# Regrouping the weight folding of a two-layer attention and expert kernel, with another order of its loads

**Trace summary.** How to read it: one execution, slowest core, us unless ns; L and a number is a source line. 1 busy time by engine, 2 the same in 40 slices (tenths; PEclk the granted TensorE clock), 3 DMA queues, 4 the chain that set the end, 5 groups by cost and what they waited for, 6 DMA issues and landing times.

```text
span 479.2 us, 8710 instructions
## 1 busy us (share of the span) xinstructions
PE 422.6 (88%) x2940; PEld 302.5 (63%) x2940; DVE 353.1 (74%) x858; ACT 273.9 (57%) x683; POOL 157.0 (33%) x282
## 2 busy tenths in 40 slices
PE   5879988138999989999999999999999989889974
PEld 2466767133666655666777777777777757666743
DVE  3999997306777734999777878778887784658775
ACT  3456451114777740248666766667666675557872
POOL 4987553240000007454334433344433440101100
PEclk9999899659999999999999999999999999999998
DMA  7984187971111002700000000000000000000001
GB/s 201 309 228 133 39 313 249 359 249 45 45 46 37 28 28 78 273 3 0 1 0 3 1 1 0 2 1 1 1 2 0 1 0 3 1 0 1 22 31 38
DMA packets 32651, 33.23 MB, mean 69 GB/s; under 512 B 10592, under 2 KB 27488, under 8 KB 32352
## 3 DMA queue, kind: packets, MB, share of 16 engines
q1 hardware_dynamic: 31840, 30.59, 20.0%
q0 software_dynamic: 768, 2.10, 1.4%
HBM read 27.96 MB, written 4.72 MB: 68 GB/s over the span
## 4 chain that ended last, share of the span: by engine, by line
PE 75%; DVE 10%; ACT 6%; DMA 5%; issue 2%; POOL 1%; SPq 0%; ACTq 0%; DVEq 0%; POOLq 0%
PE psum L1341 16%; PE psum L1272 8%; PE psum L1364 6%; PE psum L1353 6%; PE psum L1410 6%; PE psum L1386 6%; PE psum L1374 5%; DMA big<-in_L_ffn_down_w_dram 4%; PE psum L1122 3%; PE psum L1274 3%; PE psum L1480 2%; PE psum L1108 2%; DVE big L952 2%; PE psum L1491 1%; DVE ln_sb L969 1%
## 5 line engine op out<-in xcount | busy, mean ns | idle before, releaser
L1341 PE MATMUL psum<-lnT,a_all 128*128 128x256 f32 x384 | 91.1, 387 | 1.0 <-ACT lnT L608 0.7
L1341 PEld LDWEIGHTS psum<-lnT,a_all 128*128 128x128 f32 x384 | 70.4, 190 | 21.1 <-issue 11.5
L952 DVE TENSOR_TENSOR big<-psum,rope_sb 128x768 f32<-128x768 f32 x64 | 58.2, 952 | 33.9 <-PE psum L1341 33.8
L417 POOL TENSOR_TENSOR big<-big 64x512 f32<-64x512 f32 x31 | 39.2, 1266 | 114.9 <-DVE big L952 114.9
L625 ACT ACTIVATE ln_sb<-psum,nmax 128x256 f32<-128x256 f32 x128 | 60.2, 481 | 19.8 <-DVE nmax L960 19.8
L969 DVE TENSOR_SCALAR ln_sb<-ln_sb,rsum 128x256 f32<-128x256 f32 x128 | 62.7, 550 | 1.1
L637 ACT COPY big<-psum 128x512 f32<-128x512 f32 x64 | 34.4, 589 | 45.0 <-PE psum L1374 45.0
L960 DVE TENSOR_REDUCE nmax<-psum 128x2 f32<-128x512 f32 x64 | 41.2, 686 | 7.6 <-PE psum L1364 7.4
L418 POOL TENSOR_TENSOR big<-big 64x512 f32<-64x512 f32 x31 | 39.6, 1277 | 1.8
L547 ACT COPY ln<-big 128x1024 f32 x21 | 21.9, 1047 | 27.6 <-DMA big<-in_L_ffn_down_w_dram 16.7
L1272 PE MATMUL psum<-wst,lnT 128*32 128x512 f32 x120 | 36.1, 593 | 0.6 <-DVE wst L862 0.2
(11 more groups left out here) (215 smaller groups left out, 926.5 us busy)
## 6 DMA issues: line engine op xcount, KB each, us to landing
big<-in_L_ffn_gate_w_dram SPq DMA_DIRECT2D x1, 4096.0 KB, 15.6
big<-in_L_ffn_up_w_dram SPq DMA_DIRECT2D x1, 4096.0 KB, 15.5
big<-in_L_ffn_down_w_dram SPq DMA_DIRECT2D x2, 2048.0 KB, 17.5
big<-in_L_xattn_Wq_dram SPq DMA_DIRECT2D x1, 2048.0 KB, 13.3
big<-in_L_xattn_Wo_dram SPq DMA_DIRECT2D x1, 2048.0 KB, 10.0
big<-in_L_xattn_w_kc_q_dram SPq DMA_DIRECT2D x1, 1536.0 KB, 17.7
moe_in<-zero SPq DMA_DIRECT2D x1, 1280.0 KB, 6.5
ln_sb<-moe_in SPq DMA_DIRECT2D x10, 128.0 KB, 2.1
```

What stands on the lines that cost most here:

```text
L952: ins = dve.tensor_tensor(prod[:, s % 2, at, :], q, rope_sb[:, k], ALU.mult)
L1341: mm = pe.matmul(ps[bank + j // 2][:, (j % 2) * N:(j % 2 + 1) * N], a_all[:, p, c, at:at + P], lnT[:, c, b * N:(b + 1) * N], start=(c == 0 ...
```

**Timings so far.**

| what | value |
|---|---|
| time, median of 3 | 480.82 us (478.89 to 482.53) |
| the profiled execution | 481.02 us, span 479.2 us |
| busy share PE / DVE / ACT / POOL | 88% / 74% / 57% / 33% |
| 12 to 72 us: PE, DVE busy, granted clock | 51.17 us, 57.72 us, 0.97 |
| 92 to 110 us: PE, DVE busy, granted clock, DMA share | 5.70 us, 2.54 us, 0.56, 0.82 |
| DVE waiting for the summed masks (L790 for L1192) | 3.9 us in 3 waits, the longest 2.1 us |
| issue of gate, up, first and second half of down | 56.90, 74.14, 78.06, 86.48 us |
| PE's and ACT's wait for the down weights | 15.5 us and 16.7 us, ending at 104.16 and 104.86 |
| the last 19 us: PE busy, granted clock | 10.25 us, 0.91 |

**Computes.**

```python
def layer(x, ctx):                       # x (4, 256, 256), ctx (4, 256, 64)
    # block 1: similarity attention; ctx gives the adjacency
    sim = (ctx @ Wq.T) @ (ctx @ Wk.T).T / 16      # summed over 4 heads
    mask = sim >= top_k(sim, 76)[..., -1:]
    A = sigmoid(sim) * mask
    A = (A + A.swapaxes(-1, -2)) * 0.5
    x = x + (1 - g) * layernorm(x) + g * A        # g = sigmoid(gamma)
    # block 2: one of 8 experts for each token
    h = layernorm(x)
    route = sigmoid(h @ router)
    e = argmax(route)
    x = x + route[e] * ((silu(h @ gate[e]) * (h @ up[e])) @ down[e])
    # block 3: attention with 16 heads on a latent context
    q = rope((layernorm(x) @ Wq1.T).heads @ w_kc_q)
    kv = rope(ctx)
    s = (q @ W_qr) @ (kv @ W_kr).T
    x = x + ((softmax(s) @ kv) @ w_kc_kv.T) @ Wo.T
    # block 4: gated projection with weights in {-1, 0, 1} and rounded activations
    return x + qlinear(silu(qlinear(layernorm(x), wg)) * qlinear(layernorm(x), wu), wd)
```

**Change tried.** The weights are folded in three bunches: all heads of `a_all` after batch 0, all pairs of `m_all` after batch 1, all pairs of `fold` after batch 2, each with the transposes one pair ahead. Gate weights are loaded when all heads are done, six experts of up when `m_all` is done and the other two when `fold`'s transposes are, down as before. The rotation tables for the queries are issued ahead of the expert weights instead of behind them. TensorE, ScalarE and VectorE wait for down only at their first down projection or staging. `x` is loaded by ScalarE's queue in four parts, and the raw weights wait for its last part; the statistics of the last batch are taken after the first batch's top-k. TensorE transposes the context of one batch ahead instead of all at first. In the last block the down projection of the last tile but one comes before the last tile's transposes, behind ten matmuls without use that fill a wait.

```diff
@@ -40,8 +40,7 @@
 LOWEST = -3.0e38
 
 
-HEADS_OF = (range(0, 6), range(6, 11), range(11, HEADS), ())
-PAIRS_OF = ((), (0, 1, 2), (3, 4, 5, 6), (7,))
+HEADS_OF = ((), range(HEADS), (), ())
 
 
 def program(nc, x, ctx, w0q, w0k, gamma, router, gate_w, up_w, down_w, w1q, kcq, kckv, wqr, wkr, wo,
@@ -189,7 +188,7 @@
         psb = [ps[i].bitcast(BF16) for i in range(8)]
 
 
-        names = """x_in0 x_in1 ctx_in w0_in gam_in router_in rope_k_in wkr_in w1q_in kcq_in wo_in kckv_in
+        names = """x_in0 x_in1 x_in2 x_in3 ctx_in w0_in gam_in router_in rope_k_in wkr_in w1q_in kcq_in wo_in kckv_in
             gate_in up_in down_in zero_out ident_ok masks_ok kvr_ok ctxT_ps ctxT_ok g_ps g_ok uT_ps uT_ok
             sim_ps sim_ok sig_ok kvrT_ps kvrT_ok a_ps a_ok wkr_zero wrT_ps wrT_ok fold_ps fold_ok woT_ps woT_ok m_ps m_ok
             gam_ok adj_ok asum_ps stat_ok base_ok x1_ok stat1_ok rstd_ok ln_ok
@@ -246,23 +245,20 @@
 
         @block.sync
         def _(sp):
-            sp.dma_start(w0q_sb[:, :], w0q).then_inc(S["w0_in"], 16)
-            sp.dma_start(w0k_sb[:, :], w0k).then_inc(S["w0_in"], 16)
             sp.dma_start(ctx_sb, ctx.rearrange("b (h p) d -> p (b h) d", p=P)).then_inc(S["ctx_in"], 16)
-            for h in range(2):
-                sp.dma_start(x_sb[:, 4 * h:4 * h + 4, :], x_v[:, 4 * h:4 * h + 4, :]).then_inc(S[f"x_in{h}"], 16)
             sp.dma_start(krope[:, :, :, :], rope_k.rearrange("k (t p) j -> p k t j", p=P)).then_inc(S["rope_k_in"], 16)
             sp.dma_start(gam[:, 0:1], gamma.to_broadcast([P, 1])).then_inc(S["gam_in"], 16)
+            sp.wait_ge(S[f"x_in{B - 1}"], 16)
             sp.dma_start(w1q_sb, w1q.rearrange("(h k) m -> k h m", k=HK)).then_inc(S["w1q_in"], 16)
             sp.dma_start(kcq_sb, kcq.rearrange("h k q -> k h q")).then_inc(S["kcq_in"], 16)
 
+            sp.dma_start(router_sb[:, :, :], router.rearrange("(c p) e -> p c e", p=P)).then_inc(S["router_in"], 16)
+            sp.dma_start(wo_sb, wo.rearrange("(c p) n -> p c n", p=P)).then_inc(S["wo_in"], 16)
+            sp.dma_start(kckv_sb, kckv.rearrange("h k d -> k h d")).then_inc(S["kckv_in"], 16)
             sp.wait_ge(S["wkr_zero"], 1)
             for g, rows in enumerate((LO, HI)):
                 sp.dma_start(wkr_sb[rows, :, g * R:(g + 1) * R],
                              wkr.rearrange("(a g) c r -> g c a r", g=2)[g]).then_inc(S["wkr_in"], 16)
-            sp.dma_start(wo_sb, wo.rearrange("(c p) n -> p c n", p=P)).then_inc(S["wo_in"], 16)
-            sp.dma_start(kckv_sb, kckv.rearrange("h k d -> k h d")).then_inc(S["kckv_in"], 16)
-            sp.dma_start(router_sb[:, :, :], router.rearrange("(c p) e -> p c e", p=P)).then_inc(S["router_in"], 16)
 
 
             wqr_v = wqr.rearrange("(a g) q r -> g q a r", g=2)
@@ -276,23 +272,23 @@
             sp.dma_start(moe_in.rearrange("(s p) m -> p s m", p=P),
                          zero[:, :].unsqueeze(1).to_broadcast([P, SLOTS, D])).then_inc(S["zero_out"], 16)
 
-            sp.wait_ge(S["a_ok"], HEADS)
-            sp.dma_start(gate_sb, gate_w.rearrange("e (c p) i -> p e c i", p=P)).then_inc(S["gate_in"], 16)
-            sp.wait_ge(S["m_ok"], PAIRS)
-            sp.wait_ge(S["wrT_ps"], PAIRS)
-            sp.dma_start(up_sb, up_w.rearrange("e (c p) i -> p e c i", p=P)).then_inc(S["up_in"], 16)
-            for h, (name, count) in enumerate((("adj_ok", T), ("logit_ps", B))):
-                sp.wait_ge(S[name], count)
-                e = slice(h * E // 2, (h + 1) * E // 2)
-                sp.dma_start(down_sb[:, e], down_w[e].rearrange("e (c p) i -> p e c i", p=P)).then_inc(S["down_in"], 16)
-
-
 
             rope_v = rope_q.rearrange("k p (j n) -> p k j n", j=3)
             for chunk, row, j, at, count in ((0, 0, 0, 32, 64), (0, 64, 0, 0, 32), (0, 96, 1, 0, 32),
                                              (1, 0, 0, 0, 32), (1, 32, 1, 0, 32), (1, 64, 0, 32, 64),
                                              (2, 0, 1, 32, 64), (2, 64, 1, 32, 64)):
                 sp.dma_start(rope_sb[row:row + count, :, chunk, :], rope_v[at:at + count, :, j, :]).then_inc(S["rope_q_in"], 16)
+
+            sp.wait_ge(S["a_ok"], HEADS)
+            sp.dma_start(gate_sb, gate_w.rearrange("e (c p) i -> p e c i", p=P)).then_inc(S["gate_in"], 16)
+            for name, e in (("m_ok", slice(0, 6)), ("wrT_ps", slice(6, E))):
+                sp.wait_ge(S[name], PAIRS)
+                sp.dma_start(up_sb[:, e], up_w[e].rearrange("e (c p) i -> p e c i", p=P)).then_inc(S["up_in"], 16)
+            for h, (name, count) in enumerate((("adj_ok", T), ("logit_ps", B))):
+                sp.wait_ge(S[name], count)
+                e = slice(h * E // 2, (h + 1) * E // 2)
+                sp.dma_start(down_sb[:, e], down_w[e].rearrange("e (c p) i -> p e c i", p=P)).then_inc(S["down_in"], 16)
+
 
             sp.wait_ge(S["scat_mid"], 16)
             sp.wait_ge(S["scat_out"], 16 * (T - 1))
@@ -327,12 +323,11 @@
         @block.gpsimd
         def _(pool):
             n = [0]
-            pool.memset(lnT[:, 1, :], 0.0).then_inc(S["wkr_zero"], 1)
-
             for m, dt in ((ident, 0), (identb, 0)):
                 link(pool, "pool_step", n, pool.memset(m[:, :], 0.0))
                 pool.affine_select(out=m[:, :], in_=m[:, :], compare_op=ALU.not_equal, fill=1.0, base=0,
                                    pattern=[[-1, P]], channel_multiplier=1).then_inc(S["ident_ok"], 1)
+            pool.memset(lnT[:, 1, :], 0.0).then_inc(S["wkr_zero"], 1)
             pool.memset(neghalf[:, :], -0.5)
             pool.memset(ones[:, :], 1.0)
             pool.memset(onesb[:, :], 1.0)
@@ -448,16 +443,19 @@
                 act.wait_ge(S["ctxT_ps"], b + 1)
                 act.copy(ctxT[:, b * N:(b + 1) * N], ps[CTXT_BANK[b]][0:DC, 0:N]).then_inc(S["ctxT_ok"], 1)
 
+            act.dma_start(w0q_sb[:, :], w0q).then_inc(S["w0_in"], 16)
+            act.dma_start(w0k_sb[:, :], w0k).then_inc(S["w0_in"], 16)
+            for b in range(B):
+                act.dma_start(x_sb[:, 2 * b:2 * b + 2, :], x_v[:, 2 * b:2 * b + 2, :]).then_inc(S[f"x_in{b}"], 16)
+
+            context_T(0)
             act.wait_ge(S["g_ps"], 1)
             act.copy(g_sb[:, :], ps[2][0:DC, 0:DC]).then_inc(S["g_ok"], 1)
-            context_T(0)
-            context_T(1)
             for b in range(B):
                 act.wait_ge(S["uT_ps"], b + 1)
                 act.mul(uT[:, b * N:(b + 1) * N], ps[UT_BANK[b]][0:DC, 0:N], 1.0 / 16.0).then_inc(S["uT_ok"], 1)
-                if b == 0:
-                    context_T(2)
-                    context_T(3)
+                if b + 1 < B:
+                    context_T(b + 1)
                 for t in (2 * b, 2 * b + 1):
                     act.wait_ge(S["sim_ps"], t + 1)
                     act.copy(sim[:, t, :], ps[5 + t % 3][:, 0:N]).then_inc(S["sim_ok"], 1)
@@ -495,18 +493,22 @@
                         act.copy(tiles.rearrange("p c (f q) -> p c f q", f=3)[:, :, 0:3:2, 64:P], w[:, :, :, 32:QH])
                         act.copy(tiles[:, :, 0:64].rearrange("p c (f q) -> p c f q", f=2), w[:, :, :, 0:32])\
                            .then_inc(S["a_ok"], 1)
-                for a in PAIRS_OF[b]:
-                    act.wait_ge(S["wrT_ps"], a + 1)
-                    if a >= 2:
-                        act.wait_ge(S["fold_ps"], a - 1)
-                    act.copy(wrT[:, a % 2, :], ps[3][:, 0:3 * P]).then_inc(S["wrT_ok"], 1)
-                    act.wait_ge(S["woT_ps"], a + 1)
-                    act.copy(woT_sb[:, a % 2], ps[5 + a % 2][:, :].rearrange("p (h m) -> p h m", h=2)).then_inc(S["woT_ok"], 1)
-                    act.wait_ge(S["fold_ps"], a + 1)
-                    act.copy(fold[:, a].rearrange("p j n -> p (j n)"), ps[4][:, 0:2 * P]).then_inc(S["fold_ok"], 1)
-                    for i in ([a - 1] if a else []) + ([a] if a == PAIRS - 1 else []):
-                        act.wait_ge(S["m_ps"], i + 1)
-                        act.copy(m_all[:, i, :], ps[7][:, 0:D]).then_inc(S["m_ok"], 1)
+                if b == 2:
+                    for a in range(PAIRS + 1):
+                        if a < PAIRS:
+                            act.wait_ge(S["woT_ps"], a + 1)
+                            act.copy(woT_sb[:, a % 2], ps[5 + a % 2][:, :].rearrange("p (h m) -> p h m", h=2)).then_inc(S["woT_ok"], 1)
+                        if a:
+                            act.wait_ge(S["m_ps"], a)
+                            act.copy(m_all[:, a - 1, :], ps[7][:, 0:D]).then_inc(S["m_ok"], 1)
+                if b == 3:
+                    for a in range(PAIRS + 1):
+                        if a < PAIRS:
+                            act.wait_ge(S["wrT_ps"], a + 1)
+                            act.copy(wrT[:, a % 2, :], ps[3][:, 0:3 * P]).then_inc(S["wrT_ok"], 1)
+                        if a:
+                            act.wait_ge(S["fold_ps"], a)
+                            act.copy(fold[:, a - 1].rearrange("p j n -> p (j n)"), ps[4][:, 0:2 * P]).then_inc(S["fold_ok"], 1)
                 if b:
```

(82 more changed lines are left out.)

**Estimate beforehand.** Up to the expert stage the kernel was taken as bound by VectorE, then by a fixed chain to the scatters. Start 3.0, scatters 2.6 and end 1.3 sum to 6.9 us from 480.8: 474.0 us, range 470.0 to 478.0.

**Outcome.** The kernel now needs 1.0% less time.

The changed kernel takes 476.12 us (median; 475.54 to 479.18) against 481.76 us before (478.89 to 483.43, measured beside it), a ratio of 0.990 (0.9868 to 0.9932); the two medians divided give 0.988, so ratios that differ by 0.002 are not told apart here. The profiled execution has a span of 473.6 us, 5.6 us less than the 479.2 before. The prediction was 474.0 us.

The account below looks back on a forecast made before the run.

Parts of the forecast that it names:

- the start: Up to the expert stage: earlier top-k and shorter VectorE waits for summed masks, together about 3 us.
- the scatters: Last scatter's issue to first load of sorted tokens: earlier weight loads take about 2.6 us from 5.45; issuing stays 9.1 us.
- the end: Last two down projections, 3.50 us: one runs during the last tile's rounding, filler may keep the clock up; about 1.3 us.
- top-k begin at 9.3: At the start: top-k near 9.3 instead of 12.07 us; of these 2.8 us the put-off moments take back 1.05.
- the waits for summed masks: VectorE before the expert stage: about 1.5 of 3.9 us goes, as TensorE has fewer waits inside its folding.
- TensorE's bunches with the filler behind them: Before the expert stage: TensorE's work, some 46 us before plus 3.84 us keeping busy, ends close to VectorE's; gain could shrink.
- the down weights' landing at 104: Ahead of the first sorted-token load at 106.69: down lands before that, so loading earlier isn't worth its 10 us.
- one projection run while the last tile was being rounded: At the end: one of both last down projections can overlap the last tile's rounding; with the filler about 1.3 us.
- The other outcome that the forecast named: Sixteen heads at slow rate, fold bunch and filler ending near 83, scatters 5 us later: about 482, or 486 us.

**Why the prediction was right in size, and which of its steps missed.**

The change made the kernel 5.6 us faster (481.76 to 476.12 us), and 474.0 had been forecast: 6.9 us, made of 3.0 at the start, 2.6 at the scatters and 1.3 at the end. The direction was right. Measured, the three terms are 0.65, 3.80 and 1.59 us, with 0.44 us given back elsewhere. The time is 2.1 us off, since the kernel before also measured 0.9 us above the 480.8 that the sum began from. That the gain came within 1.3 us of the forecast is luck in part: the start fell short by 2.35 us, and the scatters and the end gave 1.49 us more than forecast.

The main cause of the gain is that the tokens reach the experts sooner, because the expert weights are nearly all in when they are scattered: the last half of down, issued at about 86 us, lands near 94 instead of 104. From the first scatter to the first expert matmul the kernel took 18.73 us before and takes 14.93 now. With only the loads put back to about their old times and to their old order, it took 18.71 us again and the time was 478.22 us instead of 476.12. With the expert weights early and only the rotation tables last it took 15.10 us and 476.39. The first scatter of the run with late loads was 2 us earlier, so the time alone shows less than the 3.8 us.

**The start was mis-sized: 3.0 us forecast, 0.65 measured.** On VectorE the sum nearly came, from other parts. The forecast had top-k begin at 9.3 instead of 12.07 us; it began at 10.53, since `x` landed only 0.5 us earlier (7.31, before 7.82) and the rest of the 1.54 us are the put-off statistics, which cost 1.05 us again later. Of the waits for summed masks 1.5 us were to go; the two ahead of the last, 0.87 and 0.92 us, went entirely. VectorE's last mask was done at 75.43 us instead of 78.03, 2.60 us earlier. What missed is the step that TensorE's bunches with the filler behind them would end close to VectorE's masks. They ended at 77.79, and VectorE waited 4.15 us for the mask sum where it had waited 2.12. The prediction said that this could shrink the gain, but left it out of the sum. The kernel before shows how little room there was:

```profile
73.64 3.84 PE L1201 MATMUL psum<-ident 128*128 128x128 f32 x32
...
78.08 0.70 PE L1189 MATMUL psum<-big,ident 128*128 128x256 f32 x2 [0.61 <-DVE big L780]
```

TensorE's filler ended at 77.48 there and TensorE waited 0.61 us for VectorE's mask. As long as TensorE's own work does not end earlier, a faster VectorE can gain little more than that here, and in the changed kernel this work ended 0.3 us later. A part of that is a shift of TensorE's clock, seen in the timeline of the changed kernel:

```profile
61.96 1.06 PE L1207 MATMUL psum<-ident,big 128*128 128x128 f32 x4
62.81 0.63 PE L1146 MATMUL psum<-ident,big 128*128 128x128 f32 x2
...
69.82 0.68 PE L1155 MATMUL psum<-bufA 128*128 128x128 f32 x4 [0.23 <-ACT fold L511]
70.34 0.38 PE L1146 MATMUL psum<-ident,big 128*128 128x128 f32 x2
```

The same pair of transposes (L1146) takes 0.63 us at the head of the bunch and 0.38 later: it begins at half clock. Ahead of it TensorE had three short waits around the router's matmuls (0.55, 0.67 and 0.36 us), and the granted clock of 58 to 64 us is 0.80. In the run with the loads put back the same three waits were there and the clock stayed at 1.00, and the bunch ended at 71.97 instead of 74.05. Of these 2.08 us, 0.79 were there already at the mask sum of 45 us (44.70 and 45.49); from the mask sum at 60 us to the end of the bunch it is 12.37 us at full clock and 13.67 in the changed kernel, so the dip costs 1.3 us. With only the rotation tables moved behind down the clock stayed at 1.00 too, and the same stretch took 12.38 us.

Nor was the filler simply waste. Without the sixteen idle matmuls between the fold bunch and the last mask sum, this sum began 1.95 us earlier but ran at half rate, and VectorE had it 0.24 us earlier. With eight of them it kept its rate; one execution took 473.26 us at the same mean clock at which the changed kernel took 475.54 to 476.18, the other three took 475.00 to 475.55, and the one of them that was profiled lost 1.81 us in a later fold bunch. That about 2 us can be had here is thus likely and not shown.

**The scatters were mis-sized the other way: 2.6 us forecast, 3.80 measured, and one step was wrong.** The forecast took the busy queues' 5.45 us from the last scatter's issue to its landing and 2.8 us on idle ones. It came down to 2.47 us, so this part gave 2.98 us by the mechanism forecast. The DMA share of 95 to 100 us fell from 1.09 to 0.29. The Trainium skill, "DMA: Bandwidth & Descriptors", section "Issuing engines are not separate DMA queues", says that transfers started by the scalar, sync or gpsimd engine end up on the same 16 DMA engines and interleave there. The traces agree: GpSimd's eight scatters landed in a median of 5.9 us while SyncE's loads were in flight throughout, and in 2.4 us in the changed kernel, where these loads ended near 94 us.

The wrong step is that the down weights' landing at 104 did not matter, being ahead of the tokens. TensorE waited for them and then ran 5.48 us of idle matmuls, to 109.64, before it transposed the first tokens. These had been asked for at 106.69 and such a load lands in 2.1 us. The remaining 0.82 us of the term come from this: the tokens alone would have been there at about 108.8. In the kernel before with only the rotation tables moved ahead, the last scatter landed after 3.09 us instead of 5.45, and the time stayed (481.86 us beside 482.08), since TensorE's filler behind the down weights ran to 109.91. Both chains had to be shortened, and the change did both.

**The end came in size, 1.3 us forecast and 1.59 measured,** but not for the reason put first. The forecast let one projection run while the last tile was being rounded, and called the filler something that may help. With the new order and without the ten idle matmuls, the stretch takes 5.57 us, as long as before (5.63); with them 4.04. The granted clock of 468 to 471 us is 0.50 without them, 1.00 in the changed kernel from 467 on, and the two last projections take 1.47 and 1.89 us instead of 1.05 each. So the new order by itself is worth 0.06 us, and it is the filler that makes the gain. Whether the order is needed beside it is open, as the filler with the old order was not run; before the change the two projections took 3.50 us, and at 1.05 us each they would take 2.1, an estimate of 1.4 us for the filler alone. The Trainium skill, "TensorE: Matmul & The Clock Gate", section "What's actually happening", has the same two levels, 1.2 GHz after idling and 2.4 GHz when busy; 1.89 against 1.05 us for eight equal matmuls agrees with that.

The other outcome that the forecast named, sixteen heads at the slow rate of before (6.84 us for six) and a fold bunch with its filler that ends near 83 us, did not come: the heads took 12.49 us in one bunch (0.78 us each, not 1.14), and the bunch with its filler ended at 77.79. The forecast set the 83 against 74, but 73.64 is where the bunch ended before; with its filler it was 77.48.

What stays open is why TensorE's clock dips at other places from run to run with the same program up to there. The rows show only that the half rate follows on short waits around the router's matmuls in some executions and not in others. The parts of the change ahead of 27 us (the queue of `x`, the put-off statistics, the contexts one batch ahead) and the regrouped folding apart from the loads were not run by themselves, nor was a kernel without the idle matmuls ahead of the first tokens.

**What to carry to other kernels.**

When one engine's chain is shortened at a meeting point, look up the end of the other engine's work there, its filler included, and put the later of the two into the sum. Here VectorE gained 2.60 us and the kernel 0.65, and the 0.61 us that TensorE had waited for VectorE before the change would have said so. A filler ahead of a wait is part of the critical path too: follow not only when the data lands, but what the waiting engine does between the landing and its first useful instruction. And judge a filler by the rows of what runs behind it, at both rates, before taking it out.

**What the runs showed of the hardware that was not expected.**

- Without idle matmuls behind the fold bunch a wait of 1.18 us was followed by matmuls at half rate (1.22 us for a pair instead of 0.60), after a bunch with four short waits of 0.23 to 0.56 us in its last 5 us. With 3.57 or 1.79 us of idle matmuls in that place they ran at full rate. In the run with 1.79 us, though, a mask sum at 45.45 us ran at half rate behind waits of only 0.68 and 0.36 us, and in the changed kernel, behind the same waits, it did not.
- In the kernel before, the profile gives a granted clock of 1.00 for 12 to 22 us, yet the similarity matmuls there (four in 2.07 us) are as long as those of the changed kernel at a granted clock of 0.50, and one group of them at 8.96 us in the changed kernel took 1.13. The length of equal matmuls tells more here than the clock column, and the 0.97 given for 12 to 72 us of the kernel before is too high.
- The DMA share of a stretch does not tell how long a scatter takes. In the changed kernel the first two scatters landed in 3.0 and 2.4 us at a share of 0.89 (90 to 95 us), with the last of the down weights still in flight; in the kernel before the first two took 6.6 and 5.7 us at 1.10. With only the tables moved ahead, the scatters issued at 98.41 and 99.67 landed in 3.5 us though the share of 95 to 100 us was 1.08.
- The same sixteen idle matmuls ahead of the first tokens (thirty-two entries) took 5.32 to 5.99 us in the changed kernel and its variants, released by the fifth scatter, and 5.48 us in the kernel before and 6.68 us in that one with the tables ahead, released by the down weights. In the changed kernel they ended 0.30 us before the first tokens; with the loads late the tokens waited for them.
